# The middle pass's mask blur as fp32 matmuls on the mask itself, in place of three fp16 products of its high and low parts

### What does this kernel compute?

```python
g = _gaussian_kernel()                      # 7x7, sigma 1.5
mask = jnp.clip(x, 0.0, 1.0)
for _ in range(2):
    filtered = blur(mask)
    local_mean_sq = blur(mask * mask)
    local_var = jnp.maximum(local_mean_sq - filtered * filtered, 0.0)
    edge_weight = jnp.exp(-local_var * 10.0)
    mask = edge_weight * filtered + (1.0 - edge_weight) * mask
return (mask > 0.5)
# x = x + layer2(_gn(x)); layers 0, 1 and 3: a tensor-train product, and two 3x3 convolutions with batch norm and relu
```

### Which lines change?

The blur matrix in fp32 is loaded once into a buffer of its own. The blur of the mask is two fp32 matmuls a unit that read the mask. The mask's high and low parts (ScalarE `mask_high`, GpSimd `mask_low`) are gone, four of each in a tile; the square keeps its parts. The scale 1/256 leaves the readers of `f_ps`. GpSimd's `update` of the mask waits for the blur that reads it.

```diff
+        blur = sb("p2_blur", [P, 2, HW])
-        m_hi, m_lo = sb("p2_m_hi", [P, 2, 2, C, P], F16), sb("p2_m_lo", [P, 2, 2, C, P], F16)
 ...
             def update(t, cg):
+                pool.wait_ge(f_done, t.times(8, 2 * cg + 2))
 ...
-            def mask_low(t, it, cg):
-                pool.wait_ge(m_hi_done[it], t.times(2, cg + 1))
-                pool.tensor_tensor(part(m_lo, it, cg), part(mask, t.place(2), cg), part(m_hi, it, cg), ALU.subtract).then_inc(m_lo_done[it][cg], 1)
 ...
                 need(pe, fsq_done, t.times(8, u - 1))
                 need(pe, diff_done, t.times(8, u - 1))
-                for bank, hi, lo, hi_done, lo_done, done in ((f_ps, m_hi, m_lo, m_hi_done, m_lo_done, f_done),
-                                                           (q_ps, q_hi, q_lo, q_hi_done, q_lo_done, q_done)):
-                    ... (six fp16 matmuls for each)
+                pe.wait_ge(mask_done if it else mask_in, t.times(4, 2 * cg + 2))
+                for h in range(2):
+                    last = nc.tensor.matmul(f_ps[o][:], blur[:, h, P * o:P * o + P], flat(part(mask, t.place(2), cg, h)),
+                                            start=(h == 0), stop=(h == 1))
+                last.then_inc(f_done, 1)
+                need(pe, var_done, t.times(8, u - 1))
+                pe.wait_ge(q_hi_done[it], t.times(2, cg + 1))
+                for h, v in blocks:
+                    if (h, v) == (0, 2):
+                        pe.wait_ge(q_lo_done[it][cg], t.times(1, 1))
+                    a = (b_hi, b_lo, b_hi)[v][:, h, P * o:P * o + P]
+                    last = nc.tensor.matmul(q_ps[o][:], a, flat(part(q_lo if v == 2 else q_hi, it, cg, h)),
+                                            start=(h, v) == blocks[0], stop=(h, v) == blocks[-1])
+                last.then_inc(q_done, 1)
 ...
-                act.activation(fsq[:, u % 4, :], f_ps[o][:], ACT.Square, scale=1.0 / BLUR_SCALE).then_inc(fsq_done, 1)
+                act.activation(fsq[:, u % 4, :], f_ps[o][:], ACT.Square).then_inc(fsq_done, 1)
 ...
-            def mask_high(t, it, cg):
-                ...
-                act.activation(part(m_hi, it, cg), part(mask, t.place(2), cg), ACT.Copy).then_inc(m_hi_done[it], 1)
```

More of the change, by code:

```diff
@@ L45 @@
 TAPS = 9
+HANDED = {}
 class Tile:
@@ L264, in build_blur_matrix @@
 def build_blur_matrix(nc, blur, b_hi, b_lo, ident, ident16):
+    HANDED["blur"] = blur
     with (
@@ L673, in pair @@
             return [sem(f"{name}0"), sem(f"{name}1")]
+        blur = sb("p2_blur", [P, 2, HW])
+        blur_in = sem("p2_blur_in")
         xs = sb("p2_x", [P, 4, FEAT])
@@ L722, in pass_2 @@
         mask_in = sem("p2_mask_in")
-        m_hi_done, sq_done, q_hi_done = pair("p2_m_hi"), pair("p2_sq"), pair("p2_q_hi")
-        m_lo_done = [pair("p2_m_lo0_"), pair("p2_m_lo1_")]
+        sq_done, q_hi_done = pair("p2_sq"), pair("p2_q_hi")
         q_lo_done = [pair("p2_q_lo0_"), pair("p2_q_lo1_")]
@@ L755, in _ @@
             sp.dma_start(ys[:, 0].rearrange("p w k -> p (w k)"), y1_d[0]).then_inc(y_in[0], 16)
+            sp.dma_start(blur[:].rearrange("p h n -> p (h n)"), HANDED["blur"]).then_inc(blur_in, 16)
             def slot(t):
@@ L827, in slot @@
                     update(t, 0)
-                    mask_low(t, 1, 0)
                     square_low(t, 1, 0)
@@ L836, in slot @@
                 if cur:
-                    mask_low(t, 1, 1)
                     square_low(t, 1, 1)
@@ L841, in slot @@
                 if nxt:
-                    mask_low(t + 1, 0, 0)
                     square_low(t + 1, 0, 0)
@@ L846, in slot @@
                 if nxt:
-                    mask_low(t + 1, 0, 1)
                     square_low(t + 1, 0, 1)
@@ L853, in _ @@
         def _(pe):
+            pe.wait_ge(blur_in, 16)
             def unit(t, it, cg, o):
@@ L964, in weigh, with square_high @@
                 act.activation(weight[:, u % 4, :], var[:, u % 4, :], ACT.Exp, scale=-10.0).then_inc(weight_done, 1)
-            def mask_high(t, it, cg):
+            def square_high(t, it, cg):
                 if it:
                     act.wait_ge(mask_done, t.times(4, 2 * cg + 2))
-                    need(act, q_done, t.times(8, 2 * cg - 2))
                 else:
                     act.wait_ge(mask_in, t.times(4, 2 * cg + 2))
-                    need(act, q_done, t.times(8, 2 * cg - 6))
-                act.activation(part(m_hi, it, cg), part(mask, t.place(2), cg), ACT.Copy).then_inc(m_hi_done[it], 1)
-            def square_high(t, it, cg):
                 need(act, q_lo_done[1 - it][cg], t.times(1, it))
@@ L1026, in slot @@
                 if cur:
-                    mask_high(t, 1, 0)
                     square_high(t, 1, 0)
@@ L1042, in slot @@
                     fsquare(t, 1, 0, 0)
-                    mask_high(t, 1, 1)
                 if old:
@@ L1050, in slot @@
                 if nxt:
-                    mask_high(t + 1, 0, 0)
                     square_high(t + 1, 0, 0)
@@ L1064, in slot @@
                     weigh(t, 1, 1, 0)
-                if nxt:
-                    mask_high(t + 1, 0, 1)
                 if cur:
@@ L1088, in differences @@
                 if it:
-                    dve.scalar_tensor_tensor(step[:, u, :], f_ps[o][:], -1.0 / BLUR_SCALE, m, ALU.mult, ALU.add).then_inc(diff_done, 1)
+                    dve.scalar_tensor_tensor(step[:, u, :], f_ps[o][:], -1.0, m, ALU.mult, ALU.add).then_inc(diff_done, 1)
                 else:
                     need(dve, mask_done, t.times(4, u - 3))
-                    dve.scalar_tensor_tensor(step[:, u, :], f_ps[o][:], 1.0 / BLUR_SCALE, m, ALU.mult, ALU.subtract).then_inc(diff_done, 1)
+                    dve.scalar_tensor_tensor(step[:, u, :], f_ps[o][:], 1.0, m, ALU.mult, ALU.subtract).then_inc(diff_done, 1)
                 dve.wait_ge(q_done, t.times(8, u + 1))
```

### What did one profiled run look like?

One profiled execution on the slowest core, in us unless ns is written; L12 is line 12 of the kernel. 1 busy time (PEld: TensorE's weight loads), 2 busy tenths in 40 slices (PEclk: granted clock), 3 DMA queues, 4 the chain that ended last, 5 costly groups with the idle time before them and its releaser, 6 DMA issues. The chain is left out here.

```text
span 7063.3 us, 92036 instructions
## 1 busy us (share of the span) xinstructions
PE 5775.3 (82%) x32232; PEld 3094.1 (44%) x32232; DVE 4293.5 (61%) x6989; ACT 3217.5 (46%) x4675; POOL 2569.2 (36%) x2127
## 2 busy tenths in 40 slices
PE   5999999999999999999947888888877877778000
PEld 1455555555555555555524444444444444444000
DVE  8333333333333333333339999999999999998333
ACT  8111111111111111111137887777777777777577
POOL 0111111111111111111136666666666666665000
PEclk6999999999999999999978999999999999999555
DMA  0111111111111111111122222222222222221899
GB/s 8 61 55 55 73 55 55 73 55 55 73 55 55 73 55 55 73 55 55 67 89 90 97 97 96 92 92 96 96 91 93 96 97 97 97 91 63 326 425 408
DMA packets 117720, 685.64 MB, mean 97 GB/s; under 512 B 30712, under 2 KB 35064, under 8 KB 35192
## 3 DMA queue, kind: packets, MB, share of 16 engines
q1 hardware_dynamic: 117248, 679.22, 25.8%
HBM read 340.48 MB, written 338.69 MB: 96 GB/s over the span
## 5 line engine op out<-in xcount | busy, mean ns | idle before, releaser
L515 PE MATMUL p_tt<-tt_hi,p_xT_hi 128*128 128x512 f16 x4096 | 1552.8, 379 | 20.3 <-issue 19.1
L515 PE MATMUL p_tt<-tt_lo,p_xT_hi 128*128 128x512 f16 x4096 | 1552.6, 379 | 0.0
L515 PE MATMUL p_tt<-tt_hi,p_xT_lo 128*128 128x512 f16 x4096 | 1552.6, 379 | 0.0
L598 DVE SCALAR_TENSOR_TENSOR p_x<-p_tt,p_x 128x512 f32<-128x512 f32 x256 | 177.1, 692 | 1745.7 <-PE p_tt L515 1745.7
L556 ACT ACTIVATE p_xT_hi<-p_tr 128x512 f16<-128x512 f32 x256 | 132.5, 603 | 1991.3 <-PE p_tr L505 1991.3
L477 POOL TENSOR_TENSOR p_x_var<-p_x_mv,p_eps 128x1 f32<-128x1 f32 x256 | 76.1, 297 | 2453.3 <-DVE p_x_mv L603 2453.3
L814 POOL TENSOR_TENSOR p_q_lo<-p_sq,p_q_hi 128x1024 f16<-128x1024 f32 x256 | 578.0, 2258 | 333.8 <-ACT p_q_hi L981 333.8
L1102 DVE SCALAR_TENSOR_TENSOR p_step<-p_weight,p_step 128x512 f32<-128x512 f32 x512 | 686.8, 1361 | 9.8 <-ACT p_weight L964 4.3
L869 PE MATMUL p_f<-p_m_hi,blur_hi 128*128 128x512 f16 x1024 | 329.7, 406 | 365.9 <-issue 322.0
L515 PEld LDWEIGHTS p_tt<-tt_hi,p_xT_hi 128*128 128x128 f16 x4096 | 401.0, 98 | 492.1 <-issue 23.1
L515 PEld LDWEIGHTS p_tt<-tt_hi,p_xT_lo 128*128 128x128 f16 x4096 | 400.8, 98 | 483.2 <-issue 0.2
(11 more groups left out here) (135 smaller groups left out, 11883.8 us busy)
## 6 DMA issues: line engine op xcount, KB each, us to landing
x_rows<-p_x SPq DMA_DIRECT2D x128, 1024.0 KB, 5.3
y_rows<-p_y SPq DMA_DIRECT2D x128, 1024.0 KB, 3.9
p_y<-y_rows SPq DMA_DIRECT2D x128, 1024.0 KB, 6.8
p_x<-x_rows SPq DMA_DIRECT2D x128, 1024.0 KB, 7.1
p_x<-in_x_dram SPq DMA_DIRECT2D x64, 1024.0 KB, 6.8
out_dram<-p_relu SPq DMA_DIRECT2D x64, 1024.0 KB, 9.1
y_stats<-p_y_st SPq DMA_DIRECT2D x128, 24.0 KB, 1.5
p_bias<-in_L_conv_bias_dram SPq DMA_DIRECT2D x1, 1024.0 KB, 4.6
```

Source lines behind the costliest of these rows:

```text
L515: last = nc.tensor.matmul(tt_ps[n % 2][:], a[:, k, :], group(b[:, k, :], n), start=(k == 0 and i == 0), stop=(k == BLOCKS - 1 and i == 2))
L598: dve.scalar_tensor_tensor(group(x1[:], g), tt_ps[g % 2][:], 1.0 / TT_SCALE, group(xs[:, t.place(2)], g), ALU.mult, ALU.add).then_inc(x1_d ...
```

### What were the times without the change?

| what | before |
|---|---|
| time, median of 3 runs (lowest to highest) | 7066.21 us (7064.22 to 7066.52) |
| span of the profiled execution | 7063.3 us |
| busy share of the span: PE, DVE, ACT, POOL | 82%, 61%, 46%, 36% |
| busy in the 200 us from 4600 to 4800 (middle pass): PE, DVE, ACT, POOL | 160.45, 187.73, 156.63, 132.84 us |
| mean granted TensorE clock there | 0.91 of full speed |
| L809 POOL, low part of the mask, 128x1024, x256 | 574.4 us, 2244 ns each |
| L814 POOL, low part of the square, 128x1024, x256 | 578.0 us, 2258 ns each |
| L974 ACT, high part of the mask, from 4400 to 6300, x170 | 180.3 us, 1060 ns each |
| L1089 and L1092 DVE, difference of blur and mask, from 4400 to 6300 | 675 ns each |

### What happened to the run time?

The kernel now needs 3.5% less time.

The changed kernel takes 6820.02 us, median of 4 runs (6815.62 to 6822.5), against 7066.36 us (7064.22 to 7068.11): ratio 0.9649, 95% interval 0.9635 to 0.9663, or 246 us less. All of it lies in the middle pass. From the first to the last start of VectorE's weighting of the step (L1102, now L1092) it was 6518.4 - 3676.3 = 2842.1 us and is 6266.3 - 3673.4 = 2592.9 us, 249 us less.

What follows compares the result with a forecast made beforehand. VectorE was taken to set the middle pass's pace: about 3 us of its excess and 1 us of its waits go, about 4 us less a tile, times 64 tiles 230 us less, 6840 us, range 6730 to 7000.

Steps and rivals of the forecast that it cites:

- VectorE sets the pace: Middle pass, 64 tiles of about 45 us: VectorE is busy 187.73 us of 200, part of that standing still.
- Its excess on the weightings and the thresholds: VectorE's operations on two SBUF operands, eight and four a tile, take 9.7 us a tile too long, put down to GpSimd.
- 30% of its work, so about 3 us of VectorE's excess: The change takes 9.0 us a tile from GpSimd, 30% of its work, so about 3 us of VectorE's excess goes.
- The shorter way between mask and blur: Both steps gone between mask and blur, and 4.2 us a tile off ScalarE: about 1 us of VectorE's remaining waits.
- TensorE's price: An fp32 matmul is two passes of 0.435 us: a unit's blur goes from 1.29 to 1.74 us, 3.6 us a tile.
- That it fits: TensorE's busy time goes from 36.1 us of a 45 us tile to 39.7, which still fits.
- less idling would spare it half-pace stretches: On TensorE, less idling should spare it stretches at half pace; no size given.
- The strongest way to the other side: TensorE becomes the bound: 48.6 us a tile, 7290 us at worst, 7180 at half that excess; chance of slower 0.12.

### Why was the prediction right, and which of its steps was not?

The kernel became 246 us faster, where 230 us (6840 us) were predicted. The main cause is that two of the four GpSimd subtractions taken out of each tile, which made the low part of the mask for the next tile's first blur, had lengthened an unbroken row of GpSimd operations beside four VectorE operations on two SBUF operands (two weightings of the step, two thresholds of the mask). Idle subtractions put back in all four places took the time from 6820 to 7091 us; in the two other places alone, to 6826 us. With the fp16 blur kept and only these four subtractions left out, the kernel took 6830 us.

That VectorE sets the pace, and that part of its busy time is standing still beside GpSimd, was right. Its excess on the weightings and the thresholds was put at 9.7 us a tile and 3 us of that were to go. Per tile the two groups together took (456.3 + 278.4) / 42.25 = 17.4 us and now take (464.7 + 99.8) / 39.1 = 14.4 us: 3.0 us less. In the Trainium skill, SBUF — State Buffer, "Who interferes with whom", a VectorE instruction with two SBUF inputs and a GpSimd instruction that reads SBUF contend, because the second input comes through a read interface that both share; the page calls the shared ports an exclusive lock. The traces agree: with one operand in PSUM such an instruction took 0.69 us while a GpSimd subtraction ran (675 ns on average), with both in SBUF up to 2839 ns.

The step that failed is "30% of its work, so about 3 us of VectorE's excess". The size is right and the reasoning is not, so that it fits is luck: the excess does not go with GpSimd's share of work. One subtraction behind the row costs 165 us, three of which one stands ahead of the row cost 158 us, and the two that meet no such VectorE operation cost 6 us, which is inside the interval. By that, taking away the middle pair alone should have left the time about as it was; no run did that.

The shorter way between mask and blur was put at 1 us a tile of VectorE's waits. VectorE's idle time did fall by that, from (1900 - 1768.1) / 42.25 = 3.1 us to (1600 - 1514.8) / 39.1 = 2.2 us a tile, but it earned little: with ScalarE's copies back it is (1600 - 1480.2) / 39 = 3.1 us again, and the kernel took only 13 us more, where 1 us a tile is 64. VectorE then came later to the row and stood less at it: the weighting took 1408 ns in place of 1499. With the fp16 blur, which waits for those copies, and without GpSimd's low part, the kernel took 6830 us as well. With the four idle subtractions the way was short, and the gain was gone all the same.

TensorE's price was right: an fp32 blur of a unit was put at 1.74 us and takes 1.72 us (four records from 5000.18, the next matmul at 5001.90). That it fits was right too. TensorE's busy time went from 36.1 to 1481.8 / 39.1 = 37.9 us a tile, not to 39.7. That less idling would spare it half-pace stretches came true in part: before, the twelve matmuls of the unit at the tile's end took 5.1 us in the tile read (5008.13 to 5013.20, granted clock 0.50), where twelve take 2.6 at full pace; now four fp32 records take 3.5 us for 1.7, in 31 of 39 tiles. The granted clock from 4400 to 6000 went from 0.93 to 0.97. On the Trainium skill's page FP8 and Floating Point Precision, "TensorE Precision Notes", true fp32 takes four passes. The traces agree in time: 0.43 us a record, two records a matmul, against 0.215 us for an fp16 matmul of 512 columns.

The strongest way to the other side, TensorE as the bound, did not come: with the fp16 blur kept and only GpSimd's low part left out, the kernel took 6830 us, the same as 6833 us with fp32 and equal ScalarE work. So fp32 matmuls were not what made it faster, and within the intervals not what held it back. They were the means by which GpSimd's part could go. Beside a long row they did not come free: with the four idle subtractions back the kernel is slower than the one before by 23 us (ratio 1.0032, 1.0019 to 1.0044), with the same number of GpSimd operations and less ScalarE work.

Still open is whether the row could be broken up by order alone; no run tried it. Of the 2.6 us a tile that one more subtraction behind the row cost, VectorE's weightings and thresholds took 1.6 us ((428.8 + 162.7) / 36.9 = 16.0 us for 14.4) and its idle time 0.8 us ((1600 - 1490.5) / 36.9 = 3.0 us for 2.2); what made the idle time longer was not tested by itself. The subtraction ahead of the row was never put back alone, and all four together cost 271 us, less than 165 + 158. The runs also leave open why TensorE runs at half pace in 31 tiles and at full pace in 8, behind the same gap.

### What carries over to other kernels?

Where VectorE and GpSimd both work on two SBUF operands, look at the timeline for unbroken rows of GpSimd operations and count the VectorE operations beside them; an operation in such a row costs its length, and the same one elsewhere can cost nothing. Before a dearer instruction is refused, see whether its engine waits on another: here TensorE's extra work lay in idle time. A sum that comes out right does not prove its terms; only putting the same operation back in different places showed that the share was the wrong measure.

### What did the runs show of the hardware?

VectorE and GpSimd took turns. In a row of GpSimd operations one waiting VectorE operation came through at each change: VectorE's took 2.6 to 2.8 us, where one that does not wait takes 0.7, and the GpSimd operation behind it took 2.57 us in place of 2.13. So VectorE was slowed to one operation for each of GpSimd's, not stopped until the row's end.

TensorE's fp32 unit at the tile's end came at either pace behind the same gap: in the changed kernel, behind 2.23 us, at full pace in 8 of 39 tiles (1.95 us, granted clock 1.00, which is 2.4 GHz) and at half pace in 31 (3.55 to 3.65 us, granted clock 0.51 in the tile read, which is 1.2 GHz). One tile at full pace is no sign that the half pace is gone.
